# Attention with one head in each group of 32 partitions, scores in three passes, and maxima read two PSUM banks at a time

### What is the reference?

```python
q = (x @ W_q).reshape(b, t, 16, 8).transpose(0, 2, 1, 3)
lat = layernorm(x @ W_dkv) * ln_gamma + ln_beta       # 32 wide
k = (lat @ W_uk).reshape(b, t, 16, 8).transpose(0, 2, 1, 3)
v = (lat @ W_uv).reshape(b, t, 16, 8).transpose(0, 2, 1, 3)
q, k = apply_rope(q), apply_rope(k)
scores = einsum('bhqd,bhkd->bhqk', q, k) / sqrt(8)
scores = where(causal, scores, -inf)
out = einsum('bhqk,bhkd->bhqd', softmax(scores), v)
return out.transpose(0, 2, 1, 3).reshape(b, t, 128) @ W_o
```

### What does the change do?

A head now owns 32 partitions. Its q stack holds four blocks of 8 rows (q parts 0, 1, 2, 0), and a second one holds parts 1 and 2 and two rows of the maximum. k comes in three stacks: k0 (part 0 three times, part 1 once), k1 (part 2 three times) and k2 (part 1 twice, and ones). A score block is three accumulating matmuls of 32, 24 and 18 rows; the maximum uses the first pass alone. The causal mask of the maximum is added in 32-row slices. Maxima are grouped: 12 groups over two heads and two banks, 12 over one head and one bank, 24 reductions a unit; their matmuls stand between the three passes of the other pair of heads. The maximum has two parts in place of three, and VectorE splits it. The masks are made in the projection phase and pass through DRAM.

```diff
-        o = dst[:, tiles(h), :].rearrange("p t (s d h) -> p t h s d", s=2, d=HALF)
+        o = dst[:, tiles(h), :].rearrange("p t (h s d) -> p t h s d", s=2, d=HALF)
...
+        sp.wait_ge(s["mask_made"], 3)
+        sp.dma_start(keep.mask_parts[0], keep.ident_b[:, :]).then_inc(s["mask_out"], 16)
+        sp.dma_start(keep.mask_parts[1], maskneg[:, :]).then_inc(s["mask_out"], 16)
+        sp.wait_ge(s["mask_out"], 32)
+        for j in range(G):
+            for tile, src in ((keep.mask_i, keep.mask_parts[0]), (keep.mask_m, keep.mask_parts[1])):
+                sp.dma_start(tile[j * RG:(j + 1) * RG, :, :], src.rearrange("(r i) m -> i r m", i=RG)).then_inc(s["mask_in"], 16)
...
+                    sp.dma_start(out[0:PARTS, :, at].rearrange("i r t -> r i t"), parts[:, n, j % 2, :, :]).then_inc(sent[n][j % 2], 16)
+                    if n == 0:
+                        sp.dma_start(out[PARTS, :, at], parts[:, n, j % 2, 0, :]).then_inc(sent[n][j % 2], 16)
...
+        nc.gpsimd.memset(maskneg[:, :], 0.0).then_inc(s["mask_made"], 1)
+        pool.wait_ge(s["mask_made"], 1)
+        nc.gpsimd.affine_select(out=maskneg[:, :], in_=maskneg[:, :], compare_op=ALU.is_ge, fill=-1e30, base=0,
+                                pattern=[[-1, P]], channel_multiplier=1).then_inc(s["mask_made"], 1)
+        pool.wait_ge(s["ident"], 16)
+        nc.gpsimd.tensor_copy(keep.ident_b[:, :], keep.ident[:, :]).then_inc(s["mask_made"], 1)
...
-KROWS = PAIRS * HD
-SROWS = KROWS + PARTS
+RG = 32
 HALFQ = 512
 LEAD = 1.33
-ROWS_LATER = 5
-OUTPUT = -1
-SPARE = 3
+ROWS_LATER = 4
 LAG = 2
-
-
-STACK_DMAS = PARTS + PAIRS
+MAX_PARTS = 2
+STACKS = ("q", "q2", "k0", "k1", "k2")
+STACK_DMAS = 6 * G
+SENT = (32, 16)
+ONES_AT = 2 * HD
 
 
 def load_stacks(engine, keep, u, done):
 
-    b, g, r = u // G, u % G, u % RING
-    q_src, k_src = (x.rearrange("i (d h) t -> (i d) h t", h=H)[:, g * G:(g + 1) * G, b * T:(b + 1) * T]
-                    for x in (keep.q_parts, keep.k_parts))
-    for i in range(PARTS):
-        at = i * PARTS * HD
-        engine.dma_start(keep.k_stack[r][at:at + PARTS * HD, :, :], k_src).then_inc(done, 16)
-        for j in range(PARTS):
-            engine.dma_start(keep.q_stack[r][at + j * HD:at + (j + 1) * HD, :, :], q_src[i * HD:(i + 1) * HD]).then_inc(done, 16)
+    b, g, st = u // G, u % G, keep.stacks[u % RING]
+    at = slice(b * T, (b + 1) * T)
+    for j in range(G):
+        rows = slice((g * G + j) * HD, (g * G + j + 1) * HD)
+        q_src, k_src = keep.q_parts[:, rows, at], keep.k_parts[:, rows, at]
+        o = j * RG
+        engine.dma_start(st["q"][o:o + RG, :], q_src).then_inc(done, 16)
+        engine.dma_start(st["k0"][o:o + 3 * HD, :], k_src[0:1].to_broadcast([3, HD, T])).then_inc(done, 16)
+        engine.dma_start(st["k0"][o + 3 * HD:o + RG, :], k_src[1]).then_inc(done, 16)
+        engine.dma_start(st["k1"][o:o + 3 * HD, :], k_src[2:3].to_broadcast([3, HD, T])).then_inc(done, 16)
+        engine.dma_start(st["k2"][o:o + 2 * HD, :], k_src[1:2].to_broadcast([2, HD, T])).then_inc(done, 16)
+        engine.dma_start(st["q2"][o:o + 2 * HD, :], q_src[1:3]).then_inc(done, 16)
+
+
+ROUNDS = (("k0", "q", RG), ("k1", "q", 3 * HD), ("k2", "q2", 2 * HD + MAX_PARTS))
...
+KINDS = (("F", 0), ("F", 1), ("F", 2), ("F", 3), ("D", 0), ("D", 1), ("M", 16, 1), ("M", 25, 1), ("M", 8, 16))
+
+
+def max_groups(pair):
+
+
+    heads = (2 * pair, 2 * pair + 1)
+    wide = [(k, heads) for k in KINDS[3:]]
+    single = [(k, (j,)) for k in KINDS[:3] for j in heads]
+    return wide, single
...
+    def give(prefer):
+        nonlocal unit, given, want_wide
+        if not any(left[p][n] for p in range(2) for n in left[p]):
+            if unit + 1 == UNITS:
+                return False
+            unit += 1
+            next_unit()
+        for name in (("wide", "single") if want_wide else ("single", "wide")):
+            for pair in (prefer, 1 - prefer):
+                if left[pair][name]:
+                    stream.append(("G", unit, left[pair][name].pop(0)))
+                    want_wide = name != "wide"
+                    given += 1
...
+    fill(int(per_unit * LEAD), 0)
+    before = len(stream)
+    for i in range(UNITS * len(steps)):
+        u, k = divmod(i, len(steps))
+        at, w = sum(s[3] for s in steps[:k]), steps[k][3]
+        pairs = []
+        for pair in range(2):
+            first = len(stream)
+            fill(per_unit * (LEAD + u + (at + w * (pair + 1) / 2) / width), 1 - pair)
+            if pair and taken_from(i - 1) is not None and i:
+                stream.append(("OUT", taken_from(i - 1), None))
+                want_wide = True
+            pairs.append(range(first, len(stream)))
+        places.append(pairs)
+    stream.append(("OUT", 2 * UNITS - 1, None))
+    return stream, before, places
...
-    ps_sm = ctx.enter_context(nc.psum_tensor("b_ps_sm", [P, 4 + SPARE, HALFQ], F32))
-    ps_s = ps_sm[:, 0:4, :].rearrange("p (a b) q -> p a b q", a=2)
+    ps_s = ctx.enter_context(nc.psum_tensor("b_ps_s", [P, 2, 2, HALFQ], F32))
+    ps_m = ctx.enter_context(nc.psum_tensor("b_ps_m", [P, 3, HALFQ], F32))
...
+    slot_of = [0 if what == "G" and len(task[1]) == 2 else 2 for what, _, task in stream]
+    slot_before, seen = [], {}
+    for at, bank in enumerate(slot_of):
+        slot_before.append(seen.get(bank))
+        seen[bank] = at
...
+        def full_blocks(u, at, kind, heads):
+
+            st, bank, qt = stacks[u % RING], slot_of[at], NT // 2 + kind[1]
+            for n, j in enumerate(heads):
+                o = slice(j * RG, (j + 1) * RG)
+                mm = nc.tensor.matmul(ps_m[:, bank + n, :], st["q"][o, qt * P:(qt + 1) * P], st["k0"][o, 0:HALFQ], start=True, stop=True)
+            mm.then_inc(s["cand"], 1)
+            yield
+
+        def diagonal_blocks(u, at, kind, heads):
+
+            st, bank, first = stacks[u % RING], slot_of[at], kind[1] * (NT // 2)
+            for r in range(G):
+                for n, j in enumerate(heads):
+                    o = slice(j * RG, (j + 1) * RG)
+                    out = ps_m[:, bank + n, :].rearrange("p (s c) -> p s c", c=P)
+                    masked = keep.mask_m[o, r, r * RG:P].unsqueeze(1).to_broadcast([RG, G, P - r * RG])
+                    nc.tensor.matmul(out[:, :, r * RG:P], keep.mask_i[o, r, :], masked, start=(r == 0), stop=False, skip_group_check=True)
+                if r % 2:
+                    yield
+            for x in range(G):
+                for n, j in enumerate(heads):
+                    o = slice(j * RG, (j + 1) * RG)
+                    block_at = slice((first + x) * P, (first + x + 1) * P)
+                    mm = nc.tensor.matmul(ps_m[:, bank + n, x * P:(x + 1) * P], st["q"][o, block_at], st["k0"][o, block_at],
+                                          start=False, stop=(x == G - 1), skip_group_check=True)
+            mm.then_inc(s["cand"], 1)
+            yield
+
+        def mixed_blocks(u, at, kind, heads):
+
+            st, bank = stacks[u % RING], slot_of[at]
+            where = [(half * (NT // 2), kind[1] + x * kind[2]) for half in range(2) for x in range(2)]
+            for x, (base, spot) in enumerate(where):
+                qt, kb = base + spot // 8, base + spot % 8
+                for n, j in enumerate(heads):
+                    o = slice(j * RG, (j + 1) * RG)
+                    mm = nc.tensor.matmul(ps_m[:, bank + n, x * P:(x + 1) * P], st["q"][o, qt * P:(qt + 1) * P],
+                                          st["k0"][o, kb * P:(kb + 1) * P], start=(x == 0), stop=(x == G - 1), skip_group_check=True)
+            mm.then_inc(s["cand"], 1)
+            yield
+
...
+                emit = {"F": full_blocks, "D": diagonal_blocks, "M": mixed_blocks}[task[0][0]]
+                yield from emit(u, at, *task)
...
-                for jj in range(2):
-                    j = 2 * hp + jj
-                    mm = nc.tensor.matmul(ps_s[:, hp, jj, 0:w], k_stack[r][0:SROWS, j, kb * P:(kb + 1) * P],
-                                          q_stack[r][0:SROWS, j, lo:lo + w], start=True, stop=True)
+                between = maximum_scores(places[i][hp])
+                for n, (kn, qn, rows) in enumerate(ROUNDS):
+                    for jj in range(2):
+                        o = (2 * hp + jj) * RG
+                        mm = nc.tensor.matmul(ps_s[:, hp, jj, 0:w], st[kn][o:o + rows, kb * P:(kb + 1) * P],
+                                              st[qn][o:o + rows, lo:lo + w], start=(n == 0), stop=(n == len(ROUNDS) - 1))
+                    if n < len(ROUNDS) - 1:
+                        next(between, None)
                 mm.then_inc(s["scores"], 1)
-                maximum_scores(cut[hp])
+                for _ in between:
+                    pass
...
+        def take_top(u, at):
+
+            dve.wait_ge(s["reduced"], at + 1)
+            if u:
+                dve.wait_ge(s["cand"], turn_of_rows[u - 1] + 1)
```

(170 more changed lines are left out.)

73 lines of the change are left out of this document (30 added, 43 removed).

### What does the profiler show before the change?

The page is one execution under the profiler, slowest core; times in us unless marked ns, Lnnn a source line. Parts: engine busy times, 40 slices in busy tenths (PEclk is TensorE's granted clock), DMA queues, the critical chain, the costliest instruction groups (busy, mean ns, idle before and its releaser), DMA issues. The chain is left out here.

```text
span 1290.7 us, 23507 instructions
## 1 busy us (share of the span) xinstructions
PE 1062.6 (82%) x6680; PEld 585.1 (45%) x6680; DVE 891.7 (69%) x2533; ACT 619.4 (48%) x1301; POOL 451.6 (35%) x556
## 2 busy tenths in 40 slices
PE   4766589999999999999868984999457599489991
PEld 3444234444444444444255652666333466356660
DVE  4899588888888888888065672777463666457772
ACT  5654126666666666666726521554240265135540
POOL 1155211122222222111202773666510057636664
PEclk9677569999999999999987996999875699889996
DMA  2013323222343233220000131333400011223326
GB/s 79 13 62 101 88 51 73 41 61 62 63 87 60 49 69 66 61 61 18 11 3 15 54 84 51 88 88 87 148 20 0 1 36 53 78 69 87 90 78 207
DMA packets 85222, 81.05 MB, mean 63 GB/s; under 512 B 15093, under 2 KB 70694, under 8 KB 85066
## 3 DMA queue, kind: packets, MB, share of 16 engines
q1 hardware_dynamic: 75626, 60.00, 19.4%
q0 software_dynamic: 9216, 19.02, 4.6%
q10 hardware_dynamic: 256, 0.53, 0.2%
HBM read 51.65 MB, written 30.59 MB: 64 GB/s over the span
## 5 line engine op out<-in xcount | busy, mean ns | idle before, releaser
L896 DVE TENSOR_REDUCE b_mx<-b_ps_sm 128x1 f32<-128x512 f32 (+3 forms) x768 | 379.7, 550 | 64.2 <-PE b_ps_sm L812 36.3
L775 ACT ACTIVATE b_probs<-b_ps_sm 128x1024 f32<-128x1024 f32 (+3 forms) x384 | 290.8, 808 | 196.6 <-PE b_ps_sm L850 195.9
L828 PE MATMUL b_ps_o<-b_probs,v 128*9 128x512 f32 (+3 forms) x1536 | 161.4, 493 | 0.5 <-POOL b_probs L756 0.3
L756 POOL TENSOR_SCALAR_AFFINE_SELECT b_probs<-b_probs 128x512 f32<-128x512 f32 x128 | 81.5, 636 | 202.4 <-ACT b_probs L775 202.4
L808 PE MATMUL b_ps_sm<-b_k_stack,b_q_stack 72*128 72x512 bf16 (+1 forms) x480 | 143.9, 340 | 1.2
L812 PE MATMUL b_ps_sm<-b_maskneg,b_ident_b 128*128 128x128 bf16 x512 | 114.7, 229 | 0.0
L850 PE MATMUL b_ps_sm<-b_q_stack,b_k_stack 75*128 75x512 bf16 (+1 forms) x480 | 110.6, 327 | 0.0
L1141 POOL DMA_INDIRECT slots<-f2rows,f2slot x64 | 63.3, 989 | 120.4 <-ACT f2rows L1225 101.2
L1432 POOL DMA_INDIRECT parted<-f1e_y,f1e_xs x80 | 76.6, 958 | 63.7 <-DVE f1e_y L1529 62.8
L1432 POOL DMA_INDIRECT parted<-f2e_y,f2e_xs x80 | 76.7, 958 | 63.5 <-DVE f2e_y L1529 62.6
L808 PE MATMUL b_ps_sm<-k_stack,q_stack 72*128 72x512 bf16 (+3 forms) x288 | 89.7, 361 | 10.8 <-POOL b_maskneg L730 9.8
(11 more groups left out here) (310 smaller groups left out, 2014.9 us busy)
## 6 DMA issues: line engine op xcount, KB each, us to landing
b_k_stack<-k_parts SPq DMA_DIRECT2D x30, 192.0 KB
b_q_stack<-q_parts SPq DMA_DIRECT2D x90, 64.0 KB
f1e_xs<-slots SPq DMA_DIRECT2D x80, 65.0 KB, 1.9
f2e_xs<-slots SPq DMA_DIRECT2D x80, 65.0 KB, 1.8
f1e_back<-parted SPq DMA_DIRECT2D x4, 1024.0 KB, 9.1
f2e_back<-parted SPq DMA_DIRECT2D x4, 1024.0 KB, 9.1
k_stack<-k_parts SPq DMA_DIRECT2D x18, 192.0 KB
q_stack<-q_parts SPq DMA_DIRECT2D x54, 64.0 KB
```

The costliest lines, as they stand in the source:

```text
L756: nc.gpsimd.affine_select(out=blk, in_=blk, compare_op=ALU.is_ge, fill=0.0, base=0, pattern=[[0, G], [1, P]], channel_multiplier=-1).then_ ...
L775: nc.scalar.activation(probs[:, i % 3, 2 * hp:2 * hp + 2, 0:w], ps_s[:, hp, :, 0:w], ACT.Exp, scale=SCALE).then_inc(s["exp"], 1)
L828: mm = nc.tensor.matmul(ps_o[32 * j:32 * j + HD + 1, lo - hf * HALFQ:HALFQ], keep.v[:, b * NT + kb, g * G + j, :], probs[:, i % 3, j, 0:w] ...
L896: nc.vector.tensor_reduce(mx[:, u % 2, c // HALFQ, j * NT + qt:j * NT + qt + 1], ps_sm[:, bank_of[at], 0:keys], AX_X, ALU.max).then_inc(s[ ...
```

### How fast was the old version?

| what | us |
|---|---|
| time, median of 3 runs | 1292.37 |
| span of the profiled execution | 1290.7 |
| TensorE busy | 1062.6 |
| VectorE busy | 891.7 |
| ScalarE busy | 619.4 |
| GpSimd busy | 451.6 |
| stretch 300 to 460 us, TensorE busy of 160 | 159.25 |
| stretch 300 to 460 us, VectorE busy of 160 | 135.62 |
| stretch 300 to 460 us, ScalarE busy of 160 | 104.23 |

### What happened to the run time?

The edit cost 7.0% of the run time.

The changed kernel takes 1384.11 us (median of 4 runs, 1378.96 to 1384.99) against 1292.33 us for the kernel before: a ratio of 1.070, 95% interval 1.068 to 1.072. It is slower by 92 us. The profiled execution spans 1383.3 us, 92.6 us more than before.

What follows compares the result with a forecast made beforehand. Attention was taken as 30 us a unit, TensorE and VectorE nearly full, VectorE's maxima the longest term. Savings of 30 us (steady units), 5 us (first maxima) and 7 us (mask) gave 1292 - 42 = 1250 us, range 1200 to 1315.

Steps and rivals of the forecast that it cites:

- VectorE's saving: Attention maxima on VectorE: 24 reductions over the same elements take 22.8 us a unit instead of 26.4, 3.6 us less.
- The estimate of 1 us a unit given back for splitting the maxima: Splitting the maxima moves from GpSimd to VectorE with a longer last reduction, leaving VectorE 2.6 us less per unit.
- The mechanism of row groups: TensorE in attention: three score passes pay only if matmuls in different row groups run together, as shown for column groups.
- period 28 us: Steady attention unit: 28 us, hand-overs through three banks eating part; saves 2 us on some 15 units, 30 us.
- Three passes: TensorE's scores in attention: 1.5 times as long for two heads together, about 23 us per unit, under VectorE's time.
- A gain of 5 us: Start of attention: the first 1.33 units, with maxima alone, save 5 us.
- The forecast of 7 us: Before attention: making the mask early removes most of a 9.8 us TensorE wait, saving 7 us.
- The rival: Attention: 32-row matmuls and some 330 weight loads overlap badly, TensorE 33 us a unit, 1330 us; slower overall given 0.24.

### Why was the prediction wrong?

**Main cause.** The kernel became 92 us slower mainly because the maxima are handed between TensorE and VectorE through one two-bank slot and one one-bank slot. When the two-bank slot comes free, VectorE has at most one reduction of 0.68 us left, while TensorE, in its program order, can have a long stretch of score and value matmuls ahead of the refill, 1.3 us from the release to the refill in one hand-over read from the trace. So VectorE waits for TensorE and, at the next group, TensorE for VectorE: in a stretch of 300 us VectorE stood idle 0.75 us before each of 102 two-bank reductions. With the maxima taken one bank at a time in three banks in turn, and the rest of the change kept, the kernel took 1312 us, 72 of the 92 us less, although VectorE then has 12 reductions more a unit (four heads of one batch, 16 units in all); its idle time before reductions fell from 154.3 to 89.7 us over the run. With the same one-bank maxima in only two banks it took 1374.5 us, 62 us more than in three.

**VectorE's saving, mis-sized.** The prediction counted 148 ns saved for each reduction less and 3.6 us a unit. The mean durations came as forecast, 1222 ns for two banks and 684 for one, but consecutive reductions overlap, and the sum of means counts the overlap as work. The busy time of all maxima reductions went from 379.7 to 349.8 us, which is 1.9 us a unit; and of that the merging of two banks is the smaller part, as the kernel with one bank at a time had 361.0 us with 192 reductions more, 58 ns each. The rest comes from filling every bank, in place of reductions of 128 to 384 keys. The estimate of 1 us a unit given back for splitting the maxima was about right (a last reduction of 0.42 us in place of an operation of 0.19 us, then 0.18 and 0.19 us for the two parts, 0.6 us more).

**The mechanism of row groups, right.** It said that matmuls of two heads in different row groups run together. Two score matmuls of 32 rows and 512 columns took 0.39 us together from start to end in the records of one hand-over, no longer than one record has by itself (a mean of 406 ns), and eight maxima matmuls of the other heads started 10 ns behind them and ended with them. The Trainium skill, page "TensorE: Matmul & The Clock Gate", Part 3 (packing small matmuls), says that matmuls in distinct row groups run concurrently; the trace agrees for two and for four heads at once.

**The term that failed: "period 28 us".** The prediction gave 30 us a unit before, took 2.6 us off VectorE's work, and let the hand-overs through three banks that alternate two and one "eat part", so that 2 us were left. They ate the whole gain and more than 5 us beyond it: the unit went from 29.5 to 35.4 us, measured by the exponentials done in 300 us. The mistake was to size a pair of coupled engines by the busy time of the busier one. The banks were counted (three before, three after), not what each of them leaves VectorE to do at the moment of release: two reductions with three banks in turn, one with a slot of two and a slot of one. Of the 92.6 us between the two profiled executions, 77.3 lie in the stage where steps and maxima run together.

**Three passes.** The prediction held TensorE's work, 23 us a unit, to be out of the way under VectorE's. That count was too low: TensorE was busy for 29.9 us a unit in the changed kernel (253.15 us over 8.5 units), and VectorE for 23.8. The work is not out of the way either: with the middle pass left out the kernel took 1329 us, 55 us less, with TensorE busy for only 79% of the stretch. Halving what VectorE reads gave 1310 us. With the 72 us of one bank at a time these gains would add up to more than twice the loss, so they overlap; that each shortens the same chain, from a free slot to its next reduction, is argued and not shown. With one bank at a time, all three passes were in place and a unit took 30.3 us against 29.5 before. TensorE was then busy for 28.7 us of a unit, 95% of the time, so with this work on TensorE a unit of 28 us was out of reach there even with the hand-over mended.

**The lower clock, not foreseen.** TensorE was granted its full 2.4 GHz over the stretch of 300 to 600 us before, and a mean of 0.87 of it after, the two levels being 1.00 and 0.50. It went along with the waits and costs again: the windows below, of the exponentials alone (18.6 us a unit), give 17.0 us of them in 30 us at full clock (33 us a unit) and 7.71 us in 18 us at half clock (43 us a unit).

```profile
220.00:235.00 15.00, 8.66 (x13) 1.00 0.27 99
235.00:250.00 15.00, 8.34 (x10) 1.00 0.03 11
408.00:426.00 18.00, 7.71 (x9) 0.50 0.03 5
```

A mean of 0.87 means that the half level held for 26% of the stretch. If a unit took 33 us all through, the steady stage of some 15 units would be about 40 us shorter than with 35.4 us; that is an estimate from these windows, and the fall was not switched off by itself. With one bank at a time the clock was 0.96, with the middle pass left out 0.99. The clock by itself does not explain the loss: with the turned outputs and maxima put in the slot not used last it was 0.97 and the kernel still took 1364 us, and with one-bank maxima it was 0.94 in two banks and 0.96 in three, 62 us apart.

**The ends.** A gain of 5 us was forecast for the first units' maxima, and they lost 9.4 us: their first 30 us ran at half clock in both kernels, VectorE was busy 29.0 us of them before, with seven banks, and 23.7 us after, with two slots. The first exponential came at 177.9 us before, at 186.4 after, and with one-bank maxima at 185.0 us in three banks and at 192.0 in two. The forecast of 7 us from making the mask ahead of attention failed too: TensorE's first maxima matmul came at 145.3 in place of 146.2 us, 0.9 us earlier. Of the 9.8 us that it had waited, 7.2 stayed as a wait at the change of phase, and the last matmuls of the projections started 1.7 us later (136.97 against 135.26). The steps at the end, with no maxima, grew from 34.2 to 40.7 us. With three passes and one-bank maxima they took 38.0 us and with two passes 36.2, so the passes account for a part; in the changed kernel the clock was 0.66 in the first 15 us of that stage.

**The rival.** The strongest way to slower was named as small matmuls and weight loads that do not overlap, 33 us a unit and 1330 us. The direction was right and the cause was not: the matmuls of different row groups overlap, and most of the loss is waits between the engines. TensorE's busy time, 29.9 us a unit, does lie between the 23 us counted and these 33.

**What stays open.** Why the clock falls, how much of the 92 us goes through it, and the 20 us that one bank at a time still loses to the kernel before. Of the 17.2 us between the two profiled executions 7.1 lie before the first exponential (185.0 against 177.9 us), 6.2 in the stage of steps and maxima together (442.7 against 436.5 us) and 3.8 in the steps at the end (38.0 against 34.2 us); the causes of these were not tested one by one.

### What carries over to other kernels?

When two engines pass tiles through a few banks, ask at each release how long the other engine can go on with what is already filled, and compare that with the longest stretch of other work in the refiller's program order. Merging two banks in one instruction saved 58 ns each time here, 11 us over the run, and took a task out of flight; taking the maxima apart again and using the three banks in turn made the kernel 72 us faster. Count the busy time of the engine that is said to be out of the way from a trace, too. Size such a change by the hand-over, not by the busy time of the busier engine.

### What did the runs show of the hardware?

The granted clock does not follow TensorE's busy share alone. It was 1.00 at 99.6% busy, 0.96 at 95%, 0.87 at 84%, but 0.99 at 79% with the middle pass left out, and 0.99 at 87% with half of each reduction. Windows of 2 us in the changed kernel around one fall (TensorE busy, clock, DMA, GB/s):

```profile
402.00:404.00 2.00, 1.82 (x30) 1.00 0.18 62
404.00:406.00 2.00, 1.89 (x41) 1.00 0.20 70
406.00:408.00 2.00, 1.05 (x15) 0.83 0.12 39
408.00:410.00 2.00, 2.00 (x12) 0.50 0.00 1
...
424.00:426.00 2.00, 2.00 (x25) 0.50 0.22 36
426.00:428.00 2.00, 2.00 (x20) 0.55 0.87 260
428.00:430.00 2.00, 1.71 (x27) 1.00 0.22 64
```

The engine had been busy for more than nine tenths of the time up to 406 us, then stood for about one microsecond, and the clock went to half for some 20 us, although it was busy nearly all of that time. The Trainium skill, page "TensorE: Matmul & The Clock Gate", Part 1 (the clock gate), says that the gate is set by how busy TensorE has been recently; here the 20 us at half clock went along with a busy engine (17.26 us of the 18 from 408 to 426), so that the busy share of the rows alone does not explain it.
